# Post-norm block on eight cores: two groups' queries and keys in the prologue, their weights in other buffers, and every transpose as a DMA on SyncE's queue

### What does this kernel compute?

```python
x = L0_attn_x                                       # (8, 4096, 1024) f32
# attention: 16 heads of 64, softmax in blocks of 64 positions
q, k, v = split(x @ W_qkv.T + b_qkv); q = q / 8
attn = softmax(einsum('bhnld,bhnmd->bhnlm', blocks64(q), blocks64(k)))
out = einsum('bhnlm,bhnmd->bhnld', attn, blocks64(v)) @ W_out.T + b_out
x = layernorm(x + out)
# FFN, hidden size 3072, int32 weights scaled by 1/127
h = silu(x @ wg.T) * (x @ wu.T)
x = layernorm(x + h @ wd.T)
```

### What was edited?

Queries and keys of group 1 are worked out in the prologue, between those of group 0, and are kept in three free rows of x1 (units 0 to 5) and in the old qk buffer. The input of group 0 is loaded into x1T, so that group 1's has its own place from the start. The first query and key weights lie in hT (units 0 to 5) and in parts 10 and 11 of the down buffer, so that ten of the twelve loads of down weights wait for nothing. All transposes are DMAs with transpose=True on SyncE's queue, from SBUF to SBUF; pT has two buffers, and the identity matmuls, their PSUM tiles and ScalarE's copies are gone. On SyncE's queue a tile is stored three tiles later in program order than it was, and the transposes stand between the loads: that of unit c comes after the load into the slot that tile 2c+5 leaves free. The query and key weights are stored in bf16 at group 3 and not at group 2, so their casting loads are made once more.

```diff
 def keep_at(kind, c):
 
     if kind == "qk":
-        return 2
+        return 3
     if c >= 16:
         return 0
     return 1 if c % 2 else 2
...
         KEPT[_t] = _n[_key]
 
 
-_A = [("q", 0, 0), ("q", 0, 1)] + [("v", 0, l) for l in range(4)] + [("q", 0, c) for c in range(2, NU)]
-_A += [("w", 0, l) for l in range(4)]
+_A = [("q", 0, 0), ("q", 0, 1)] + [("v", 0, l) for l in range(4)] + [("q", 0, 2)]
+for _c in range(3, NU):
+    _A += [("q", 0, _c), ("q", 1, _c - 3)]
+_A += [("q", 1, _c) for _c in range(NU - 3, NU)] + [("w", 0, l) for l in range(4)]
 for _a in range(1, NS):
-    _A += [("v", _a, l) for l in range(4)] + [("q", _a, c) for c in range(NU)] + [("w", _a, l) for l in range(4)]
+    _A += [("v", _a, l) for l in range(4)]
+    _A += [("q", _a, c) for c in range(NU) if _a > 1]
+    _A += [("w", _a, l) for l in range(4)]
 BEFORE = {t: u for u, t in zip(_A, _A[1:])}
+
...
+        pT = sb("pT", 2 * 1024)
         th = sb("th", 2 * 512, F32)
...
-            return wd[:, c * 2048:(c + 1) * 2048]
+
+            if c < 6:
+                return hT[:, c * 2048:(c + 1) * 2048]
+            return wd[:, (c + 4) * 2048:(c + 5) * 2048]
+
+        def qk_of(a, c):
+
+            if a == 1 and c < 6:
+                return x1[:, 4 * E:7 * E].bitcast(BF16)[:, c * 1024:(c + 1) * 1024]
+            o = ((NU * a + c) % 3) * 1024
+            return qk[:, o:o + 1024]
+
+        def x_of(a):
+
+            return x1T if a == 0 else xT
 
...
         def _(sq):
             for dst, src in ((ident, ident_in), (bqkvT, bqkvT_in), (boutb, bout_in)):
                 sq.dma_start(out=dst[:], in_=src).then_inc(d_const, 16)
-            for tile in TILES:
+            def transpose_x1(a):
+                if a > 0:
+                    sq.wait_ge(p_u, MCH * a)
+                for l in range(4):
+                    g = 4 * a + l
+                    sq.wait_ge(v_nb, g + 1)
+                    sq.dma_start(out=x1T[:].rearrange("p (k j) -> p k j", j=512)[:, :, l * 128:(l + 1) * 128],
+                                 in_=x1b[:, (g % 2) * E:(g % 2 + 1) * E], transpose=True).then_inc(d_xt[g % 2], 16)
+
+            def transpose_p(a, c):
+                n = NU * a + c
+                o = (n % 2) * 1024
+                if n >= 2:
+                    sq.wait_ge(p_o, n - 1)
+                sq.wait_ge(v_p, 2 * n + 2)
+                sq.dma_start(out=pT[:, o:o + 1024].rearrange("p (q m) -> p q m", m=128),
+                             in_=pm[:, o:o + 1024], transpose=True).then_inc(d_pt[n % 2], 16)
+
+            for c in range(NU):
+                transpose_p(0, c)
+            def keep(tile):
+                kept = wqk_s if tile[0] == "qk" else wgu_s
+                sq.wait_ge(d_cast[slot(tile)], LANDED[tile])
+                sq.dma_start(out=kept[tile[2]], in_=ring_of(tile)).then_inc(d_keep[slot(tile)], 16)
+
+            def load(tile):
                 kind, s, c = tile
-                kept = wqk_s if kind == "qk" else wgu_s
                 at = keep_at(kind, c)
-                if is_kept(tile):
-                    sq.wait_ge(d_cast[slot(tile)], LANDED[tile])
-                    sq.dma_start(out=kept[c], in_=ring_of(tile)).then_inc(d_keep[slot(tile)], 16)
-                elif not is_cast(tile):
-                    if s == at + 1:
-                        first = (kind, at, c)
-                        sq.wait_ge(d_keep[slot(first)], KEPT[first])
-                    wait_slot_free(sq, tile)
-                    sq.dma_start(out=ring_of(tile), in_=kept[c]).then_inc(d_load[slot(tile)], 16)
+                if s == at + 1:
+                    first = (kind, at, c)
+                    sq.wait_ge(d_keep[slot(first)], KEPT[first])
+                wait_slot_free(sq, tile)
+                sq.dma_start(out=ring_of(tile),
+                             in_=(wqk_s if kind == "qk" else wgu_s)[c]).then_inc(d_load[slot(tile)], 16)
+
+            for i, tile in enumerate(TILES):
+
+                before = TILES[i - RING] if i >= RING else None
+                step = before if before and before[0] == "gu" else None
+                if step and step[2] == 0:
+                    transpose_x1(step[1])
+                if i >= 3 and is_kept(TILES[i - 3]):
+                    keep(TILES[i - 3])
+                if not is_cast(tile):
+                    load(tile)
+                c = unit_at(soft_slot, step[2]) if step else None
+                if c is not None and step[1] + 1 < NS:
+                    transpose_p(step[1] + 1, c)
             for l in range(4):
                 sq.wait_ge(d_y[l], 16 * NS)
...
-                if a > 0:
+                if a > 1:
                     g.wait_ge(p_k, NU * a)
                     g.wait_ge(p_v, 8 * a)
-                g.dma_start(out=xT[:], in_=xT_in[a]).then_inc(d_xT, 16)
+                g.dma_start(out=x_of(a)[:], in_=xT_in[a]).then_inc(d_xT if a > 0 else d_xT0, 16)
 
             def load_x(gt):
+                if 4 <= gt < NX1:
+                    g.wait_ge(p_s, NU + 2 * (gt - 4) + 2)
                 if gt >= NX1:
                     old = gt - NX1
...
-                if q < NU:
-                    g.wait_ge(p_k, NU + q + 1)
+                if q >= 10:
+                    g.wait_ge(p_k, QK_NO[1, q - 4])
...
+            load_xT(1)
             for c in range(2, NU):
                 load_qk(c)
             for l in range(4):
                 load_x(l)
             load_halves(wo, wo_in, 0, d_wo)
             load_halves(wo, wo_in, 1, d_wo)
-            load_xT(1)
-            load_cast(("gu", 0, 0))
-            load_cast(("gu", 0, 1))
+            for j in range(RING):
+                load_cast(("gu", 0, j))
+            for q in range(5):
+                load_wd(q)
             g.wait_ge(d_const, 16 * 3)
             for l in range(4):
                 add_bias(l)
-            for j in range(2, RING):
-                load_cast(("gu", 0, j))
-            for q in range(NU, MCH // 2):
+            for q in range(5, MCH // 2):
                 load_wd(q)
             for l in range(4):
                 rstd1(l)
             for j in range(RING, MCH):
                 load_cast(("gu", 0, j))
-                if j >= 9 and j % 2 == 1:
-                    load_wd((j - 9) // 2)
-                if j == 12:
-                    for l in range(3):
-                        load_x(4 + l)
+            for l in range(3):
+                load_x(4 + l)
             for s in range(NS):
                 a = s + 1
 
...
                     tile = ("qk", a, c)
                     wait_tile(tn, tile)
                     w = ring_of(tile)
                 else:
                     if a == 0:
+                        if c == 0:
+                            tn.wait_ge(d_xT0, 16)
+                        tn.wait_ge(d_qk[c], 16)
+                    elif c == 0:
                         tn.wait_ge(d_xT, 16)
-                        tn.wait_ge(d_qk[c], 16)
                     w = qk_first(c)
                 for wi, done in ((0, p_q), (1, p_k)):
                     wait_banks(("q", a, c), wi)
                     for k in range(KCH):
                         i = tn.matmul(ps_a[:, wi * 512:(wi + 1) * 512],
                                       w[:, wi * 1024 + k * 128:wi * 1024 + (k + 1) * 128],
-                                      xT[:, k * 512:(k + 1) * 512],
+                                      x_of(a)[:, k * 512:(k + 1) * 512],
                                       start=(k == 0), stop=(k == KCH - 1))
                     i.then_inc(done, 1)
 
             def scores(a, c):
                 n = NU * a + c
-                o = (n % 3) * 1024
-                if c > 0:
...
+                if n > 0:
                     tn.wait_ge(v_sub, 2 * n)
...
-                tn.wait_ge(a_q, n + 1)
-                tn.wait_ge(a_k, n + 1)
+                tn.wait_ge(a_q, QK_NO[a, c])
+                tn.wait_ge(a_k, QK_NO[a, c])
                 for l in range(4):
                     for r in range(2):
                         i = tn.matmul(ps_s[:, r * 512 + l * 128:r * 512 + (l + 1) * 128],
-                                      qk[r * 64:r * 64 + 64, o + l * 128:o + (l + 1) * 128],
-                                      qk[r * 64:r * 64 + 64, o + 512 + l * 128:o + 512 + (l + 1) * 128],
+                                      w[r * 64:r * 64 + 64, l * 128:(l + 1) * 128],
...
                                       start=True, stop=True)
                 i.then_inc(p_s, 1)
 
-            def transposes(a, c):
+            def attend(a, c):
                 n = NU * a + c
+                o = (n % 2) * 1024
                 if n > 0:
                     tn.wait_ge(a_o, n)
-                tn.wait_ge(v_p, 2 * n + 2)
-                for q in range(8):
-                    o = (n % 2) * 1024 + q * 128
-                    i = tn.transpose(ps_t[:].bitcast(BF16)[:, q * 128:(q + 1) * 128],
-                                     pm[:, o:o + 128], ident[:])
-                i.then_inc(p_t, 1)
-
```

(145 more changed lines are left out.)

### Where does the old version spend its time?

One profiled execution on the slowest core, in us unless ns is written; L12 is line 12 of the kernel. 1 busy time (PEld: TensorE's weight loads), 2 busy tenths in 40 slices (PEclk: granted clock), 3 DMA queues, 4 the chain that ended last, 5 costly groups with the idle time before them and its releaser, 6 DMA issues.

```text
span 1642.0 us, 24085 instructions; the slowest of 8 cores (1619.3 to 1642.0 us)
## 1 busy us (share of the span) xinstructions
PE 1573.6 (96%) x8448; PEld 724.7 (44%) x8448; DVE 838.5 (51%) x1314; ACT 422.2 (26%) x609; POOL 217.2 (13%) x317
## 2 busy tenths in 40 slices
PE   4869999999799999999999999999999999999997
PEld 1434444444344444444444444444444444444443
DVE  1662566526555267543664446643665536644433
ACT  1412342023330233202440134302342024411110
POOL 2040113211202001022001210022000220002001
PEclk9867899999999999999999999999999999999999
DMA  9782799339933375414451243513444144312411
GB/s 156 140 139 42 145 172 190 109 81 212 231 87 122 89 211 162 116 52 143 141 156 64 89 143 129 154 52 104 143 137 119 52 141 141 129 65 83 150 63 52
DMA packets 57124, 201.35 MB, mean 123 GB/s; under 512 B 6192, under 2 KB 10288, under 8 KB 55984
## 3 DMA queue, kind: packets, MB, share of 16 engines
q0 software_dynamic: 25472, 85.99, 26.2%
q1 hardware_dynamic: 31536, 113.83, 20.7%
HBM read 218.67 MB, written 33.55 MB: 154 GB/s over the span
## 4 chain that ended last, share of the span: by engine, by line
PE 90%; DMA 6%; issue 1%; DVE 1%; ACT 1%; POOL 0%; POOLq 0%; SPq 0%; DVEq 0%; ACTq 0%
PE ps_f L529 39%; PE ps_f L545 20%; PE ps_a L433 12%; PE ps_a L413 7%; PE ps_a L487 7%; DMA ring<-wqk 3%; PE ps_t L463 2%; DMA wv_s<-wv 2%; DMA wqk_s<-ring 1%; PE ps_t L473 1%; PE ps_s L450 1%; PE ps_s L502 1%; DMA ring<-wgu_s 1%; DVE pm L760 0%; ACT pT L649 0%
## 5 line engine op out<-in xcount | busy, mean ns | idle before, releaser
L529 PE MATMUL ps_f<-x1T,ring 128*128 128x512 bf16 x3072 | 702.1, 384 | 12.3 <-DMA ring<-wgu_s 6.1
L529 PEld LDWEIGHTS ps_f<-x1T,ring 128*128 128x128 bf16 x3072 | 298.7, 99 | 368.9 <-issue 43.7
L545 PE MATMUL ps_f<-wd_s,hT 128*128 128x512 bf16 x1536 | 336.2, 379 | 1.0 <-DVE hT L780 1.0
L770 DVE SCALAR_TENSOR_TENSOR th<-th,ps_f 128x512 f32<-128x512 f32 x192 | 132.0, 687 | 394.3 <-ACT th L675 392.3
L545 PEld LDWEIGHTS ps_f<-wd_s,hT 128*128 128x128 bf16 x1536 | 149.4, 98 | 177.5 <-issue 1.5
L675 ACT ACTIVATE th<-ps_f 128x512 f32<-128x512 f32 x192 | 114.7, 597 | 307.3 <-PE ps_f L529 307.3
L433 PE MATMUL ps_a<-xT_s,ring 128*128 128x512 bf16 x768 | 173.9, 379 | 0.5 <-DMA ring<-wqk 0.4
L780 DVE TENSOR_TENSOR hT<-th,ps_f 128x512 bf16<-128x512 f32 x192 | 131.9, 687 | 61.5 <-PE ps_f L529 58.2
L827 DVE SCALAR_TENSOR_TENSOR x<-ps_f,x 128x512 f32<-128x512 f32 x64 | 44.2, 691 | 190.2 <-PE ps_f L545 190.2
L664 ACT ACTIVATE x1T<-ps_s 128x1024 bf16<-128x1024 bf16 x32 | 32.5, 1024 | 361.4 <-PE ps_s L502 361.2
L413 PE MATMUL ps_a<-wv_s,xT_s 128*128 128x512 bf16 x512 | 120.6, 393 | 4.6 <-DMA wv_s<-wv 4.6
(11 more groups left out here) (44 smaller groups left out, 811.0 us busy)
## 6 DMA issues: line engine op xcount, KB each, us to landing
ring<-wgu_s SPq DMA_DIRECT2D x144, 512.0 KB, 3.9
ring<-wgu POOLq DMA_DIRECT2D x48, 512.0 KB, 8.5
ring<-wqk_s SPq DMA_DIRECT2D x40, 512.0 KB, 3.6
x<-x POOLq DMA_DIRECT2D x32, 512.0 KB, 7.2
y<-x POOLq DMA_DIRECT2D x32, 512.0 KB, 3.1
wgu_s<-ring SPq DMA_DIRECT2D x24, 512.0 KB, 8.8
xT_s<-xT POOLq DMA_DIRECT2D x8, 1024.0 KB, 11.0
wd_s<-wd POOLq DMA_DIRECT2D x12, 512.0 KB, 11.0
```

The source lines that it names most:

```text
L529: i = tn.matmul(ps_f[:, b:b + 512], w[:, wi * 1024 + k * 128:wi * 1024 + (k + 1) * 128], x1T[:, k * 512:(k + 1) * 512], start=(k == 0), st ...
L545: i = tn.matmul(ps_f[:, b:b + 512], hT[:, m * 512 + l * 128:m * 512 + (l + 1) * 128], wd[:, m * E + half * 512:m * E + (half + 1) * 512], ...
L770: v.scalar_tensor_tensor(t, t, 1.0, ps_f[:, b:b + 512], ALU.add, ALU.mult).then_inc(v_st, 1)
```

### How fast was the old version?

| | before |
|---|---|
| Time, median of 3 (us) | 1630.31 |
| Profiled execution's own time (us) | 1643.69 |
| Its span, slowest core (us) | 1642.0 |
| Spans of the eight cores (us) | 1619.3 to 1642.0 |
| Granted TensorE clock of the eight cores, mean | 0.971 to 0.989 |
| TensorE matmuls busy | 1573.6 us (96%) |
| VectorE / ScalarE / GpSimd busy | 838.5 / 422.2 / 217.2 us |
| Mean DMA rate | 123 GB/s |

### Faster or slower?

Slower: a run takes 1.8% more time than it did.

The kernel became slower: 1659.04 us (median of 4 runs, 1655.99 to 1666.32), a ratio of 1.018 to before with a 95% interval of 1.015 to 1.022. In these runs before took 1630.4 us.

What follows compares the result with a forecast made beforehand. TensorE, busy for 96% of the span, was taken to bound the kernel; 1630 - 61 (identity matmuls) - 14 (filled prologue waits) - 4 (waits for pm) + 6 (early matmuls) + 7 (cast-tile waits) = 1564 us, range 1532 to 1600 us.

Steps and rivals of the forecast that it cites:

- the new transposes were taken as hidden: Transposing DMAs on SyncE's queue: must land within about two tiles' work, some 10 us, beside 3.9 us loads; entered as hidden.
- The removed work: Identity matmuls on TensorE, for the probabilities and x1: removing them saves 61 us in all, every one on the chain.
- 6 us for 128 matmuls: Group 1's queries and keys, moved into the first 200 us at 0.278 us a matmul, not 0.228: costs about 6 us.
- 7 us of waits for group 0's cast tiles: Group 0's FFN, some 29 us shorter while GpSimd still casts its 19 later tiles: 7 us of new waits.
- 14 us of filled waits: Prologue: group 1's queries and keys fill 14 of the 17.6 us of TensorE's waits there.
- The strongest way to the other side: Transposing DMA holds the queue about 10 us; TensorE waits in 56 units and seven group ends: about 1720 us; slower: 0.13.

### Why was the prediction wrong?

**The step that failed: the new transposes were taken as hidden.** The prediction gave each transposing DMA about 10 us until it is needed, noted that no row showed its duration, and entered zero. The main cause of the measured slowdown is that each such DMA of 256 KB goes out as 1,056 small packets, which wait among the large packets of GpSimd's casting loads. Where no weights were cast, it landed in 3.1 us (median); in the prologue in up to 42.8 us. TensorE waited 98 us for the transposed probabilities, all but 3.6 us of it in the first 720 us. Plain copies of the same bytes in 256-byte pieces, at the same places, kept the kernel at 1649 us; whole rows of 2 KB brought it to 1589 us; the pieces beside weight loads of one eighth of the bytes to 1592 us.

**The price of it.** With all transposes on TensorE and the rest of the change kept, the kernel took 1602 us, so the DMA transposes cost 57 us net. The two traces (spans of 1600.9 and 1664.8 us, of that kernel and of the changed one) split the 64 us between them: idle time rose from 54.8 to 138.1 us, 83 us, and busy time fell by only 19 us, though 59 us of transposing work had left TensorE (39.4 and 19.3 us busy in the kernel with all of it on TensorE). The missing 40 us are in part matmuls at a lower clock behind the waits (16 of them took 5.72 us instead of 3.63 us), which the prediction didn't count, and in part the next point; how they divide was not measured.

**The removed work was mis-sized.** The prediction took 61 us of busy records for the identity matmuls. In the four groups 3 to 6, where no weights are cast, the distance from one group's down matmuls to the next's was 192.0 us before (768.1 us in four) and 186.7 us with plain copies of whole rows in their place (746.6 us in four). That is 5.4 us for twelve transposes, so 43 us for 96, not 61 us. The change itself saved 4.0 us a group there (752.3 us in four). For the kernel with rows this gives 1602 - 43 + 30 us of waits = 1589 us, as measured, but in part by chance: the sum leaves out its lower clock (0.987 against 0.993 in the two traces, by estimate some 9 us) and the smaller waits that it lacks.

**The early queries and keys were priced too low.** The prediction charged 6 us for 128 matmuls done at the low clock of the prologue and 7 us of waits for group 0's cast tiles, against 14 us of filled waits: 1 us gained. With all transposes on TensorE the early queries and keys, the places of the first weights and the order of the queue gave 29 us together; they weren't tried one by one. The traces (core 1 before, span 1629.2 us, and 1600.9 us) divide it into 20 us less idle time (75.1 to 54.8 us) and 8 us less busy time (1554.1 to 1546.1 us). The low clock was not a property of the place: with the holes filled the granted clock from 60 to 140 us was 1.00 instead of 0.87. The 0.278 us a matmul behind the 6 us was read on core 5, at the lower clock that four of the eight cores had in the profiled execution of before; core 1's rows give 0.242 and 0.227 us, so 2 us. Group 0's gate matmuls waited for no tile.

**The strongest way to the other side** was a queue held for about 10 us in every unit, for about 1720 us. The direction was right, and the mechanism was another: the DMA does not hold the queue for 10 us (3.1 us from issue to landing late in the kernel); it is held up itself where casting loads run. After 720 us, in groups 3 to 7, the waits come to 3.6 us.

### What carries over to other kernels?

Before work goes to a DMA that stands between two engines, count its packets and look at what else is in the queues in that stretch, not at the mean DMA share: here the latency in a full queue went by the DMA's own number of packets and by the size of the packets beside them, and little by its own bytes. Here the transposing DMAs saved 4 us a group in groups 3 to 6 and cost 57 us over the whole kernel, so the place to try them is where the queues have room; a kernel with them there alone wasn't run. Filling TensorE's holes early can be worth more than the holes, since the granted clock rose with them here (29 us for 20 us less idle time), so time such a move alone before it is bundled with another.

### What did the runs show of the hardware?

**Two full queues sent packets one for one.** In the kernel with 256-byte pieces, from 80 to 124 us, the casting queue sent 1971 packets and SyncE's queue 1973. From the shares, a casting packet took 0.963 x 16 x 44 us / 1971 = 0.344 us of an engine and a small one 0.083 x 16 x 44 us / 1973 = 0.030 us. Each of 16 engines has 64 of a copy's 1,024 pieces, and 64 x (0.344 + 0.030) us = 23.9 us; the products that wait for the copies follow each other at 23.7 us there, and at 23.5 us with the transposing DMAs. This is an estimate: it takes the pieces as spread evenly, and the two shares add up to 104.6%; by the count alone, 1,024 packets at 1973 in 44 us take 22.8 us. It does not carry over to rows: 9 packets an engine would be through in about 4 us by it, and the median landing between 80 and 105 us was 8.7 us, for a reason that stays open. The Trainium skill, page "DMA: Bandwidth & Descriptors", section "Queues, rings and completion order", says that an engine goes round between its queues at the granularity of a packet; the two counts and this interval agree with it, if each 256-byte piece is a packet of its own, as the profile counts them.

**A transposing DMA's issue can be long.** It took 1.2 us on SyncE at best and up to 16.4 us with the queues full, where the plain copies of the probabilities in as many pieces took 0.6 to 0.7 us throughout. Whether that is what the 10 us between 1659 and 1649 us are was not settled.

**The granted clock from 60 to 140 us went with TensorE's busy time.** It was 0.81 with 48.7 us busy of 80 (the changed kernel), 0.85 to 0.87 with 59.4 us (pieces with small casting loads) and 55.6 us (before, core 1), 0.98 with 71.7 us (copies in rows) and 1.00 with 73.4 us (all transposes on TensorE).

**A clock between the two levels can belong to the execution.** From 160 to 200 us of unbroken work before, core 5 had a granted clock of 0.81, between the levels of 1.2 and 2.4 GHz, and each matmul of 512 columns took 434 to 438 ns; cores 2 to 4 had 0.81 as well, and cores 0, 1, 6 and 7 had 1.00 over the same stretch of the same program. The runs don't show why.
